# Expert matrices and bias rows of the last layer: held in SBUF and copied by ScalarE and GpSimd, bias rows through the SP queue

## Chip, cores and metric

The kernel runs on one core of one Trainium2 chip. The metric is device time in microseconds (us) of one execution, lower is better.

## What is computed

128 graphs of 64 nodes with 256 features pass through two layers, each of a graph step and a mixture of experts, with row norms between them and residual sums. The first mixture sends every token to 2 of 8 experts (gated FFN, 256 to 512 to 256). The second layer is what the change touches: three graph convolutions, then one expert of 16 per whole graph.

```python
# last layer, per graph (x is the normed input, adj its 64x64 adjacency)
x = relu(adj @ (x @ W1) + b1)
x = relu(adj @ (x @ W2) + b2)
x3 = adj @ (x @ W3) + b3 + residual
n3 = norm(x3)
scores = softmax(mean_over_nodes(n3) @ Wg + bg)      # 16 experts
e = argmax(scores)                                   # one per graph
out = x3 + scores[e] * (n3 @ We[e] + be[e])          # We[e]: 256x256, be[e]: 256
```

## The kernel before

The program is written engine by engine, with semaphores by hand; each engine's instructions stand in program order and nothing reorders them. Tokens lie in 64 tiles of 128 rows (two graphs each); four tiles make a group, so there are 16 groups of eight graphs. Three stages follow one another: stage A (first graph layer and routing, up to about 300 us), stage F (142 items of 128 rows through the first layer's experts, three float32r passes per product, up to about 1022 us) and stage C (the last layer, 16 groups).

Stage C is pipelined over three groups. In the body for step n each engine works on g = n, on gp = n-1 and gl = n-2, and prepares g1 = n+1. The names that the steps below touch:

- TensorE, `stage_c` (L1370): `layer1(g)`, `graph_expert(gl,0)`, `support2(g)`, `graph_expert(gl,1)`, `n3_transposes(gp)`, `aggregate2(g)`, `support3(g,0)`, `graph_logits(gp)`, `support3(g,1)`, `aggregate1(g1)`, `spread_gate(gp)`, `aggregate3(g)`. `graph_expert` (L1366) multiplies the rows of four graphs by `wsel`, the matrices of their experts, into bank 6 or 7.
- VectorE, `stage_c` (L1839): `stats_x3(gp)` (L1419), `finish(gl,0)` (L1827, L1833: add the bias rows `beg`, scale by the gate, add x3), `add_x2(g1)` (L1690), `stats_x2(g1)`, `finish(gl,1)`, `graph_sum(gp)` (L1784), `graph_gate(gp)` (L1798 to L1811), `lo_agg1(g1,0)` (L1757), `take_gate(gp)` (L1819, L1820), `add_x3(g,0)` (L1765), `lo_agg1(g1,1)`, `add_x3(g,1)` (L1765, L1771). `graph_gate` writes `picked` (L1807), the expert number of each of the eight graphs, on eight partitions. `take_gate` writes `expert` (L1820), the same numbers spread over 128 partitions by a small product on TensorE (`spread_gate`, L1354).
- GpSimd, `stage_c` (L759): four small instructions that turn statistics into scale and shift (`rsqrt`, L587 to L593) for gp, four indirect DMAs (`gather_y`, L743), the same four small instructions for g1 (`norm2`), four more of `gather_y`, then `gather_be(gp)`: four indirect DMAs (L752) that fetch a bias row per token by `expert`.
- SyncE (SP), which only issues DMAs, `stage_c` (L552): adjacency of g1, rows of x1 of group n+2, the store of gl's output, then `load_wsel(gp,0)` and `load_wsel(gp,1)`: for each of eight graphs it reads `picked` into a register (L548) and loads that expert's matrix, 256 KB, from HBM into `wsel` (L549).
- ScalarE, `stage_c` (L1020): `relu1(g)` (L991), `norm_x3(gp)` (L835), `copy_s2(g)`, `copy_n3T(gp)`, `relu2(g)`, `norm_x2(g1)`, `exp_lg(gp)` (L1018), `copy_s3(g,0)`, `copy_s3(g,1)` (L1006), `hi_agg1(g1)` (L987).

`beg` has one buffer, so the rows of group n may be fetched only when group n-1 is finished; `wsel` has one buffer too, in halves of two tiles.

W1 of the last layer is used as a rounded part and a remainder, `gw1_hi` (ScalarE, L936) and `gw1_lo` (VectorE, L1743); both are made during the stages before, into tiles of their own.

Of the kernel before, what the change touches and what calls it, by code (L numbers as in the profile page):

```python
# [30 lines left out]
P = 128  # L31
# [67 lines left out]
def program(nc, x, adjT, maskT, wqkT, wv, wg0, bg0, w1, w3, w2, gw, gbT, gb3, wg1, bg1, we, be, const, out):  # L99
    ctx = ExitStack()  # L100
    with ctx:
# [3 lines left out]
        def sem(name):  # L105
            return ctx.enter_context(nc.semaphore(name))
# [11 lines left out]
        work = sb("work", [P, 21504])  # L118
# [8 lines left out]
        mp = sb("mp", [P, KD, D])  # L127
        wv_sb = sb("wv_sb", [P, KD, D])
# [3 lines left out]
        gw1_hi = sb("gw1_hi", [P, KD, D], F32R)  # L132
        gw1_lo = sb("gw1_lo", [P, KD, D], F32R)
# [43 lines left out]
        hT = c(KD * GT * P, "p (k n) -> p k n", k=KD)  # L177
        sup = c(GT * D, "p (j n) -> p j n", j=GT)
        hsum = c(GT * D, "p (j n) -> p j n", j=GT)
        x3 = c(2 * GT * D, "p (s j n) -> p s j n", s=2, j=GT)  # L180
        n3T = c(GT * KD * P, "p (j k n) -> p j k n", j=GT, k=KD)
        wsel = c(GT * 2 * KD * D, "p (j b k n) -> p j b k n", j=GT, b=2, k=KD)
        beg = c(GT * D, "p (j n) -> p j n", j=GT)
        outc = c(GT * D, "p (j n) -> p j n", j=GT)
        agg_hi = w_hi[:, 0:KD * GT * P].rearrange("p (k n) -> p k n", k=KD)
        agg_lo = w_lo[:, 0:KD * GT * P].rearrange("p (k n) -> p k n", k=KD)
        assert c.at <= 21504
# [7 lines left out]
        w_raw = [Carve(stage_a_end + w * KD * F0)(KD * F0) for w in range(3)]  # L195
# [23 lines left out]
        r_a = sb("r_a", [P, HT, E0])  # L219
        r_b = sb("r_b", [P, HT, E0])  # L220
        r_c = sb("r_c", [P, HT, E0])
        r_p = sb("r_p", [P, HT, E0])
        pick = sb("pick", [P, 2, HT, E0])
        both = sb("both", [P, HT, E0])
# [27 lines left out]
        spread = sb("spread", [2 * GT, 2, GT])  # L252
        gate = sb("gate", [P, 2, GT])
        expert = sb("expert", [P, 2, GT], I32)
# [87 lines left out]
        wsel_in = [sem(f"wsel_in{pair}") for pair in range(2)]  # L342
# [23 lines left out]
        y3_mm = sem("y3_mm")  # L366
        y3_read = sem("y3_read")
        x3_done = sem("x3_done")
# [14 lines left out]
        expert_ready = sem("expert_ready")  # L383
# [18 lines left out]
        GATE_STEPS, EXP_AFTER = 10, 3  # L402
# [8 lines left out]
        def _(sp):  # L411
# [116 lines left out]
            looped(sp, FI + 5, X2_AT + 10, stage_f(1, 1))  # L528
# [5 lines left out]
            def store_out(g):  # L534
                sp.wait_ge(out_done, g.n + 1)
                sp.dma_start(tokens4(out, g.n), outc).then_inc(out_out, 16)

            def load_wsel(g, pair):

                if pair == 0:  # L540
                    sp.wait_ge(picked_ready, g.n + 1)
                    sp.sem_inc(sp_held, 1)
                wait(sp, out_mm, 2 * g.n - 1 + pair)
                sp.sem_inc(sp_held, 1)
                for j in (2 * pair, 2 * pair + 1):
                    for b in range(2):
                        row = 2 * j + b
                        e = sp.value_load(picked[row:row + 1, g.slot, 0:1], min_val=0, max_val=E1 - 1)  # L548
                        sp.dma_start(wsel[:, j, b], we[ds(e, 1), :, :].rearrange("e (k p) n -> p (e k) n", p=P)  # L549
                                     ).then_inc(wsel_in[pair], 16)  # L550

            def stage_c(nxt2, nxt, prev, last):  # L552
                def body(h, par):
# [6 lines left out]
                    if prev:  # L560
                        load_wsel(At(h, par, -1), 0)
                        load_wsel(At(h, par, -1), 1)
# [16 lines left out]
        def _(pool):  # L579
# [166 lines left out]
            def gather_be(g):  # L746

                pool.wait_ge(expert_ready, g.n + 1)
                wait(pool, out_done, g.n)
                pool.sem_inc(pool_held, 1)  # L750
                for j in range(GT):
# [7 lines left out]
            def stage_c(nxt2, nxt, prev, part=0):  # L759
                def body(h, par):  # L760
# [8 lines left out]
                    if prev:  # L769
                        gather_be(At(h, par, -1))  # L770
# [15 lines left out]
            norm2(At(0, 0))  # L786
            straight(0, 1, stage_c(True, True, False))
# [9 lines left out]
        def _(act):  # L797
# [132 lines left out]
            for s in range(2):  # L930
# [4 lines left out]
            act.wait_ge(consts_in, 16 * CONSTS)  # L935
            act.activation(gw1_hi.rearrange("p k n -> p (k n)"), gw_sb[:, 0].rearrange("p k n -> p (k n)"),  # L936
                           ACT.Copy).then_inc(gw1_hi_ready, 1)

# [40 lines left out]

            norm_x2(At(0, 0))  # L980
            for s in range(2):
                act.wait_ge(scattered[s], 2 * GT * 16 * GROUPS // 2)
# [32 lines left out]

            def exp_lg(g):
# [3 lines left out]
            def stage_c(nxt, cur, prev):  # L1020
                def body(h, par):
                    g1, g, gp = (At(h, par, d) for d in (1, 0, -1))
# [18 lines left out]
                    if cur:  # L1041
                        copy_s3(g, 0)
                        copy_s3(g, 1)
# [4 lines left out]

            hi_agg1(At(0, 0), 0)
            hi_agg1(At(0, 0), 1)  # L1050
            straight(0, 1, stage_c(True, True, False))
            straight(1, 4, stage_c(True, True, True))
            looped(act, 4, GROUPS - 2, stage_c(True, True, True))
            straight(GROUPS - 2, GROUPS - 1, stage_c(True, True, True))
            straight(GROUPS - 1, GROUPS, stage_c(False, True, True))
            straight(GROUPS, GROUPS + 1, stage_c(False, False, True))
# [3 lines left out]
        def _(pe):  # L1060
# [272 lines left out]
            def n3_transposes(g):  # L1333
                for pair in range(2):
                    pe.wait_ge(n3_done, g.n + 1)
                    wait(pe, n3T_ready, 2 * g.n - 2 + pair + 1)
                    wait(pe, expert_ready, g.n)
# [13 lines left out]
            def spread_gate(g):  # L1351

                pe.wait_ge(spread_done, g.n + 1)
                pe.matmul(bank[4][:, E1:E1 + 2 * GT], const_of("half_of", 2 * GT),  # L1354
                          spread[:, :, :].rearrange("g a j -> g (a j)"), start=True, stop=True
                          ).then_inc(spread_mm, 1)

            def graph_expert(g, pair):

                pe.wait_ge(wsel_in[pair], 4 * 16 * (g.n + 1))  # L1360
                wait(pe, ysum_done, 2 * (g.n - 1) + pair + 1)
                for j in range(2):
                    for k in range(KD):
                        for b in range(2):
                            half = slice(b * NODES, (b + 1) * NODES)
                            mm = pe.matmul(bank[6 + pair][half, j * D:(j + 1) * D], n3T[:, 2 * pair + j, k, half],  # L1366
                                           wsel[:, 2 * pair + j, b, k], start=(k == 0), stop=(k == KD - 1))
# [29 lines left out]

            pe.wait_ge(gw1_ready, 1)
            aggregate1(At(0, 0))
# [12 lines left out]
        def _(dve):  # L1412
# [310 lines left out]
            def stage_f(first, second, third):  # L1723
                def body(h, par):
# [6 lines left out]
                    if third:  # L1731
# [10 lines left out]
            dve.wait_ge(gw1_hi_ready, 1)  # L1742
            dve.tensor_tensor(gw1_lo.rearrange("p k n -> p (k n)"), gw_sb[:, 0].rearrange("p k n -> p (k n)"),  # L1743
                              gw1_hi.bitcast(F32).rearrange("p k n -> p (k n)"), ALU.subtract
                              ).then_inc(gw1_ready, 1)
# [14 lines left out]
            def add_x3(g, pair):  # L1760
                rows = slice(2 * pair, 2 * pair + 2)
                dve.wait_ge(y3_mm, 2 * g.n + pair + 1)
                if pair == 0:
                    wait(dve, x3_done, g.n)
                dve.tensor_tensor(hsum[:, rows], bank[2 + pair].rearrange("p (j n) -> p j n", j=2),  # L1765
                                  gb3_sb[:, :].unsqueeze(1).to_broadcast([P, 2, D]), ALU.add
                                  ).then_inc(y3_read, 1)
                if pair == 1:
                    dve.wait_ge(y3_read, 2 * g.n + 2)
                    wait(dve, out_done, g.n - 1)  # L1770
                    dve.tensor_tensor(x3[:, g.slot].rearrange("p j n -> p (j n)"),  # L1771
                                      hsum.rearrange("p j n -> p (j n)"),
# [16 lines left out]
            def graph_gate(g):  # L1789
# [20 lines left out]
                link(dve.tensor_scalar(spread[:, 0], const_of("own_tile", 2 * GT), lg_s[:, 3:4], None, ALU.mult))  # L1810
                link(dve.tensor_scalar(spread[:, 1], const_of("own_tile", 2 * GT), lg_s[:, 1:2], None, ALU.mult))  # L1811
# [140 lines left out]
```

## Time and profile before

| | us |
|---|---|
| median of 3 runs | 1479.81 (1479.66 to 1487.85) |
| the profiled execution's own time | 1472.8 |
| its span, first to last instruction | 1471.1 |
| TensorE busy | 1302.7 |
| VectorE busy | 755.7 |
| ScalarE busy | 578.0 |
| GpSimd busy | 647.6 |

PE stands for TensorE's matmuls, DVE for VectorE, ACT for ScalarE, POOL for GpSimd, SPq for SP's queue. An instruction's row gives its start in the span, how long it took, engine, line, operation, output and inputs; in square brackets stands how long the engine had been idle before it and who released it. Lines are those of the kernel before.

### The profile page before, as it was taken

What the parts mean: (1) busy time and instruction counts of PE and PEld (TensorE: products, weight loads), DVE (VectorE), ACT (ScalarE), POOL (GpSimd) and SP (SyncE); (2) the same over time, 40 slices, a digit from 0 to 9 for tenths busy, and PEclk for the clock granted to TensorE, in tenths of its full rate; (3) what the DMA queues carried; (4) which work ended last, traced back from release to release, by engine and by line L of the source; (5) the groups of instructions that cost most, each with busy time, mean ns of one, the idle gap of its engine ahead of it and who ended that gap; (6) DMA issues with size and microseconds to landing.
All of it is one profiled execution on the core that took longest, in us unless ns stands there. A gap on an engine that the chain in (4) does not pass through costs nothing.

```text
span 1471.1 us, 29273 instructions
## 1 busy us (share of the span) xinstructions
PE 1302.7 (89%) x7700; PEld 1102.6 (75%) x7701; DVE 755.7 (51%) x2079; ACT 578.0 (39%) x1193; POOL 647.6 (44%) x791
## 2 busy tenths in 40 slices
PE   6999888369998999999999999999887898878783
PEld 5888777348887888888888888888766666666561
DVE  2666764564443344444445444444557676666553
ACT  4877656223222232323322323233544444443340
POOL 2443147746777762541330233100565656555421
PEclk9999989579999999999999999999999999999996
DMA  8374344436666654643432443211365756667545
GB/s 266 115 224 154 104 158 161 147 115 186 199 207 217 228 186 139 182 131 100 136 116 81 144 143 96 68 57 34 103 182 173 202 180 197 190 167 192 150 119 153
DMA packets 182623, 224.49 MB, mean 153 GB/s; under 512 B 33584, under 2 KB 155312, under 8 KB 182576
## 3 DMA queue, kind: packets, MB, share of 16 engines
q1 hardware_dynamic: 140080, 121.16, 26.3%
q0 software_dynamic: 42496, 102.79, 23.9%
q8 instruction: 19, 0.31, 0.1%
q14 instruction: 28, 0.23, 0.0%
HBM read 159.40 MB, written 64.49 MB: 152 GB/s over the span
## 4 chain that ended last, share of the span: by engine, by line
PE 45%; DVE 7%; DMA 6%; issue 4%; POOL 3%; SPq 2%; ACT 1%; DVEq 0%; POOLq 0%
PE bank L1203 32%; DMA work<-in_be,expert 4%; PE bank L1227 3%; DMA work<-in_we 2%; PE bank L1321 2%; DVE work L1690 2%; POOL work L752 2%; PE bank L1195 2%; PE bank L1366 2%; PE bank L1269 1%; SPq L548 1%; PE bank L1294 1%; DVE st L1419 1%; SPq L549 1%; DVE work L1827 1%
## 5 line engine op out<-in xcount | busy, mean ns | idle before, releaser
L947 ACT ACTIVATE hsT_hi<-bank 128x512 fp32r<-128x512 f32 x142 | 85.0, 598 | 398.3 <-PE bank L1227 398.3
L1715 DVE TENSOR_TENSOR work<-bank,work 128x512 f32<-128x512 f32 x142 | 98.2, 692 | 196.2 <-ACT work L942 101.3
L1203 PE MATMUL bank<-w_hi,xsT_hi 128*128 x568 | 190.8, 417 | 0.0
L1203 PE MATMUL bank<-w_lo,xsT_hi 128*128 x568 | 179.0, 397 | 0.0
L1203 PE MATMUL bank<-w_hi,xsT_lo 128*128 x568 | 176.3, 392 | 0.0
L1708 DVE TENSOR_TENSOR hsT_lo<-bank,hsT_hi 128x512 fp32r<-128x512 f32 x142 | 98.2, 692 | 102.8 <-ACT hsT_hi L947 102.8
L617 POOL DMA_INDIRECT xs_dram<-xg,slot_now x128 | 126.4, 987 | 51.7 <-issue 33.0
L743 POOL DMA_INDIRECT work<-ys_dram,slot_now x128 | 126.0, 984 | 46.8 <-issue 33.5
L587 POOL TENSOR_TENSOR ve<-mv,cst 128x4 f32<-128x4 f32 x64 | 13.4, 209 | 295.9 <-DVE mv L1425 295.1
L639 POOL DMA_DIRECT2D w_hi<-in_w x48 | 35.8, 763 | 226.7 <-PE bank L1203 226.7
L646 POOL TENSOR_TENSOR w_lo<-work,w_hi 128x1024 fp32r<-128x1024 f32 x48 | 113.7, 2385 | 43.5 <-DMA w_hi<-in_w 23.7
L1203 PEld LDWEIGHTS bank<-w_hi,xsT_lo 128*128 128x128 f32 x568 | 107.3, 189 | 25.4
L1203 PEld LDWEIGHTS bank<-w_lo,xsT_hi 128*128 128x128 f32 x568 | 107.7, 190 | 24.8
L835 ACT ACTIVATE work<-work,shift,rstd 128x256 f32<-128x256 f32 x192 | 99.3, 589 | 65.6 <-POOL shift L593 65.6
L942 ACT ACTIVATE work<-bank 128x512 f32<-128x512 f32 x142 | 85.0, 599 | 100.8 <-PE bank L1203 100.8
L1721 DVE COPY work<-bank 128x256 f32<-128x256 f32 x142 | 60.3, 425 | 99.0 <-PE bank L1203 99.0
L1366 PE MATMUL bank<-work 128*64 128x256 f32 x512 | 70.3, 422 | 42.0 <-DMA work<-in_we 41.2
L1203 PEld LDWEIGHTS bank<-w_hi,xsT_hi 128*128 128x128 f32 x568 | 97.3, 191 | 11.8
L752 POOL DMA_INDIRECT work<-in_be,expert x64 | 67.4, 1053 | 77.7 <-DVE expert L1820 61.4
L1227 PE MATMUL bank<-cst,work 128*128 128x128 f32 x568 | 86.2, 275 | 13.4 <-POOLq L650 11.6
L1203 PEld LDWEIGHTS bank<-w_hi,hsT_hi 128*128 128x128 f32 x568 | 86.7, 189 | 14.9 <-issue 4.0
L1419 DVE BATCH_NORM_STATS2 st<-work 128x6 f32<-128x256 f32 x256 | 89.6, 411 | 11.7 <-DMA wv_sb<-in_wv 8.7
(176 smaller groups left out, 2659.3 us busy)
## 6 DMA issues: line engine op xcount, KB each, us to landing
work<-in_we SPq DMA_DIRECT2D x128, 256.0 KB, 4.3
work<-in_w POOLq DMA_DIRECT2D x48, 512.0 KB, 5.2
w_hi<-in_w POOLq DMA_DIRECT2D x48, 512.0 KB, 6.3
work<-xs_dram SPq DMA_DIRECT2D x142, 128.0 KB
ys_dram<-work SPq DMA_DIRECT2D x142, 128.0 KB
work<-in_x SPq DMA_DIRECT2D x16, 512.0 KB, 3.9
x_dram<-work SPq DMA_DIRECT2D x16, 512.0 KB, 3.0
n_dram<-work SPq DMA_DIRECT2D x16, 512.0 KB, 3.3
```

The lines of the kernel that those rows point to most:

```text
L617: pool.indirect_dma_start(xs_dram[part], IndirectOffsetOnAxis(ap=at, axis=0), xg[:, q.slot, j], None).then_inc(scattered[q.slot], 16)
L646: pool.tensor_tensor(in_ring(w_lo, w, slot), w_raw[w], in_ring(w_hi, w, slot).bitcast(F32), ALU.subtract).then_inc(lo_done, 1)
L743: pool.indirect_dma_start(yg[:, g.slot, j, c], None, ys_dram[part], IndirectOffsetOnAxis(ap=at, axis=0)).then_inc(yg_in[g.slot], 16)
L752: pool.indirect_dma_start(beg[:, j], None, be, IndirectOffsetOnAxis(ap=expert[:, g.slot, j:j + 1].bitcast(U32), axis=0)).then_inc(beg_in[g ...
L835: return [act.activation(dst[:, j], src[:, j], ACT.Identity, scale=rstd[:, j:j + 1], bias=shift[:, j:j + 1]) for j in range(GT)]
L942: act.activation(g_sb[:, i.slot], bank[2 + i.slot][:, :], ACT.Gelu).then_inc(gelu_done, 1)
L1203: mm = pe.matmul(to, a[:, k * P:(k + 1) * P], w[:, ds(w_columns + k * n, n)], start=(a is hi and w is w_hi and k == 0), stop=(a is lo and ...
L1227: mm = pe.transpose(bank[0][:, k * P:(k + 1) * P], h_sb[:, i.slot, k * P:(k + 1) * P], ident)
L1366: mm = pe.matmul(bank[6 + pair][half, j * D:(j + 1) * D], n3T[:, 2 * pair + j, k, half], wsel[:, 2 * pair + j, b, k], start=(k == 0), stop ...
L1419: ins = dve.bn_stats(st[:, j], src[:, j])
L1708: dve.tensor_tensor(hsT_lo[:, i.slot], bank[0][:, :], hsT_hi[:, i.slot].bitcast(F32), ALU.subtract).then_inc(hsT_ready, 1)
L1715: dve.tensor_tensor(h_sb[:, i.slot], bank[4 + i.slot][:, :], g_sb[:, i.slot], ALU.mult).then_inc(h_done, 1)
```

## The change

All 16 expert matrices (4 MB) are loaded once, into a new SBUF tile `we_sb`, by 16 DMAs on the SP queue, one after each of items 60 to 75 of stage F. In stage C the matrices of a group's eight graphs are copied from `we_sb` to `wsel` by engines: those of tiles 0 and 1 by ScalarE, those of tiles 2 and 3 by GpSimd, each with the expert number read from `picked` into a register. The bias rows are fetched by the SP queue, one DMA per graph that repeats one row over 64 partitions; GpSimd's four indirect DMAs and the tile `expert` are gone, and `spread_gate` carries the gate alone. The third bias is added by VectorE straight into `x3`, and `finish` works in place in `beg` and `x3`, which is stored from there. To make room, tiles of stage C take over memory of earlier stages (`hT` and `beg` that of the routing, `sup` that of stage A, `gw1_hi` and `gw1_lo` that of stage F's weights); so `gw1_hi` and `gw1_lo` are now made after the last item of stage F.

```diff
@@ SP, stage F
-            looped(sp, FI + 5, X2_AT + 10, stage_f(1, 1))
+            def load_we(h, par):
+                e = 2 * h + par - (FI + 5)
+                sp.dma_start(we_sb[:, ds(e * (KD * D), KD * D)].rearrange("p (k n) -> p k n", k=KD),
+                             we[ds(e, 1), :, :].rearrange("e (k p) n -> p (e k) n", p=P)).then_inc(we_in, 16)
+            def stage_f_we(h, par):
+                stage_f(1, 1)(h, par)
+                load_we(h, par)
+            looped(sp, FI + 5, FI + 5 + E1, stage_f_we)
+            looped(sp, FI + 5 + E1, X2_AT + 10, stage_f(1, 1))
@@ SP, stage C: load_wsel(gp, 0), load_wsel(gp, 1) become load_be(gp)
-                        sp.dma_start(wsel[:, j, b], we[ds(e, 1), :, :].rearrange("e (k p) n -> p (e k) n", p=P)
-                                     ).then_inc(wsel_in[pair], 16)
+            def load_be(g):
+                wait(sp, out_done, g.n)
+                sp.sem_inc(sp_held, 1)
+                sp.wait_ge(picked_ready, g.n + 1)
+                sp.sem_inc(sp_held, 1)
+                for j in range(GT):
                     for b in range(2):
                         row = 2 * j + b
                         e = sp.value_load(picked[row:row + 1, g.slot, 0:1], min_val=0, max_val=E1 - 1)
+                        sp.dma_start(beg[b * NODES:(b + 1) * NODES, j],
+                                     be[ds(e, 1), :].rearrange("e n -> (e n)").partition_broadcast(NODES)
+                                     ).then_inc(beg_in[g.slot], 16)
@@ GpSimd, stage C: gather_be(gp) becomes take_we(gp, 2), take_we(gp, 3)
-                    pool.indirect_dma_start(beg[:, j], None, be,
-                                            IndirectOffsetOnAxis(ap=expert[:, g.slot, j:j + 1].bitcast(U32),
-                                                                 axis=0)).then_inc(beg_in[g.slot], 16)
+            def take_we(g, j):
+                pool.wait_ge(picked_ready, g.n + 1)
+                pool.sem_inc(pool_held, 1)
+                wait(pool, out_mm, 2 * g.n)
+                pool.sem_inc(pool_held, 1)
+                for b in range(2):
+                    row = 2 * j + b
+                    e = pool.value_load(picked[row:row + 1, g.slot, 0:1], min_val=0, max_val=E1 - 1)
+                    pool.tensor_copy(wsel[:, j, b], we_sb[:, ds(e * (KD * D), KD * D)]).then_inc(wsel1_ready, 1)
@@ ScalarE, stage C (its take_we waits for out_mm 2*g.n-1+j//2 and copies with act.activation(..., ACT.Copy))
+                    if last:
+                        take_we(gl, 1)
                     if cur:
                         relu1(g, 0)
...
                         copy_s3(g, 0)
+                    if prev:
+                        take_we(gp, 0)
+                    if cur:
                         copy_s3(g, 1)
@@ TensorE
-            pe.wait_ge(gw1_ready, 1)
             aggregate1(At(0, 0))
+            pe.wait_ge(gw1_ready, 1)
...
-                pe.wait_ge(wsel_in[pair], 4 * 16 * (g.n + 1))
+                pe.wait_ge((wsel_ready, wsel1_ready)[pair], 4 * g.n + 4)
@@ VectorE
             def add_x3(g, pair):
+                if pair == 0:
+                    wait(dve, out_out, 16 * (g.n - 1))
...
-                dve.tensor_copy(gate[:, g.slot], bank[4][:, E1:E1 + GT])
-                dve.tensor_copy(expert[:, g.slot], bank[4][:, E1 + GT:E1 + 2 * GT]).then_inc(expert_ready, 1)
+                dve.tensor_copy(gate[:, g.slot], bank[4][:, E1:E1 + GT]).then_inc(gate_taken, 1)
...
-                    dve.wait_ge(beg_in[g.slot], GT * 16 * (g.used + 1))
-                    wait(dve, out_out, 16 * g.n)
+                    dve.wait_ge(beg_in[g.slot], 2 * GT * 16 * (g.used + 1))
+                    dve.wait_ge(gate_taken, g.n + 1)
```

How the instructions stand now, at three places of a step in stage C. SP's queue, from the adjacency of g1 to the first of eight reads of `picked` with its DMA (`x_dram` is x1, `in_we` the matrices, `in_be` the bias rows, `route` the memory that holds `beg`). Before:

```order
L429 DMA work<-in_adjT 64x4x64 x2
L511 DMA xg<-x_dram 128x4x256
L536 DMA out<-work 128x4x256
L548 TENSOR_LOAD picked
L548 ISA x2
L549 ISA
L549 DMA work<-in_we 128x2x256
```

After:

```order
L429 DMA work<-in_adjT 64x4x64 x2
L511 DMA xg<-x_dram 128x4x256
L547 DMA out<-work 128x4x256
L558 TENSOR_LOAD picked
L558 ISA x2
L559 ISA
L559 DMA route<-in_be 64x256
```

The queue's order is unchanged; each of its eight register reads now feeds a DMA of 64 rows of 1 KB in place of one of 256 rows.

GpSimd, from the four small instructions for g1 to the end of a step. Before:

```order
L587 TENSOR_TENSOR ve<-mv,cst 128x4
L589 TENSOR_TENSOR rstd<-ve,cst 128x4
L591 TENSOR_TENSOR shift<-mv,rstd 128x4
L593 TENSOR_TENSOR shift<-shift,cst 128x4
L743 DMA work<-ys_dram,slot_now 128x256 x4
L752 DMA work<-in_be,expert 128x256 x4
```

After, up to the second of four copies:

```order
L601 TENSOR_TENSOR shift<-mv,rstd 128x4
L603 TENSOR_TENSOR shift<-shift,cst 128x4
L753 DMA work<-ys_dram,slot_now 128x256 x4
L764 TENSOR_LOAD picked
L764 ISA x2
L765 ISA
L765 COPY work<-work 128x512
L764 TENSOR_LOAD picked
L764 ISA x2
L765 ISA
L765 COPY work<-work 128x512
```

Where four indirect DMAs stood there are now four register reads, each with a copy of 128x512.

ScalarE, from `exp_lg` over `copy_s3` to `hi_agg1`. Before:

```order
L835 ACTIVATE work<-work,shift,rstd 128x256 x4
L1018 ACTIVATE lg_e,lg_s<-lg_k 8x16
L1006 ACTIVATE work<-bank 128x512 x2
L987 ACTIVATE w_hi<-bank 128x512 x2
L991 ACTIVATE work<-bank,gbT_sb 128x512 x2
```

After:

```order
L1045 ACTIVATE lg_e,lg_s<-lg_k 8x16
L1021 ACTIVATE att<-bank 128x512
L1039 TENSOR_LOAD picked
L1039 ISA x2
L1040 ISA
L1040 ACTIVATE work<-work 128x512
L1039 TENSOR_LOAD picked
L1039 ISA x2
L1040 ISA
L1040 ACTIVATE work<-work 128x512
L1021 ACTIVATE att<-bank 128x512
L1002 ACTIVATE w_hi<-bank 128x512 x2
```

Two register reads and two copies now stand between the two halves of `copy_s3`, ahead of `hi_agg1`; the other two (of the group before) stand between `hi_agg1` and `relu1`.

## Rows read from the trace of the kernel before

**Rows 1.** Busy time in two stretches: stretch, its length, busy PE, PEld, DVE, ACT, POOL (instructions), granted clock, DMA share, GB/s

```profile
640.00:680.00 40.00, 40.00 (x251) 35.88 (x250) 17.80 (x33) 11.78 (x24) 11.60 (x9) 1.00 0.43 131
...
1200.00:1300.00 100.00, 87.61 (x511) 66.85 (x512) 64.67 (x195) 44.99 (x86) 59.53 (x83) 0.97 0.64 189
```

**Rows 2.** The chain that ended last, stage C: start, duration, what

```profile
1074.72 0.70 DVE work L1827
...
1275.64 5.90 DMA work<-in_be,expert
```

**Rows 3.** Timeline of DVE in stage C: start, duration, line, operation [idle before, releaser]

```profile
1065.40 1.23 DVE L1771 TENSOR_TENSOR work<-work 128x1024 f32<-128x1024 f32 x1
...
1242.48 0.14 DVE L1807 CAST picked<-lg_s 8x1 int32<-8x1 f32 x1
...
1254.98 0.69 DVE L1827 TENSOR_TENSOR work<-bank,work 128x512 f32<-128x512 f32 x1 [3.79 <-DMA work<-in_be,expert]
...
1266.51 0.14 DVE L1807 CAST picked<-lg_s 8x1 int32<-8x1 f32 x1
...
1269.15 0.15 DVE L1820 CAST expert<-bank 128x4 int32<-128x4 f32 x1
...
1281.65 0.69 DVE L1827 TENSOR_TENSOR work<-bank,work 128x512 f32<-128x512 f32 x1 [6.18 <-DMA work<-in_be,expert]
...
1419.46 0.69 DVE L1827 TENSOR_TENSOR work<-bank,work 128x512 f32<-128x512 f32 x1 [4.96 <-issue]
...
1466.08 0.69 DVE L1827 TENSOR_TENSOR work<-bank,work 128x512 f32<-128x512 f32 x1 [1.66 <-PE bank L1366]
```

**Rows 4.** Timeline of SP's queue: the first and the last of a group's eight issues

```profile
1243.60 0.39 SPq L549 DMA_DIRECT2D work<-in_we  x1
...
1251.61 0.37 SPq L549 DMA_DIRECT2D work<-in_we  x1
```

**Rows 5.** Issue to landing of L549 (256 KB), then of L429 (64 KB)

```profile
DMA to landing us min/median/max: 2.6/4.3/7.7
...
DMA to landing us min/median/max: 2.2/3.5/10.5
```

**Rows 6.** Timeline of POOL in stage C

```profile
1065.51 1.93 POOL L752 DMA_INDIRECT work<-in_be,expert  x1 [0.30 <-issue]
...
1251.30 0.22 POOL L587 TENSOR_TENSOR ve<-mv,cst 128x4 f32<-128x4 f32 x1
...
1262.09 0.20 POOL L587 TENSOR_TENSOR ve<-mv,cst 128x4 f32<-128x4 f32 x1 [3.01 <-DVE mv L1425]
...
1268.24 0.94 POOL L743 DMA_INDIRECT work<-ys_dram,slot_now  x1 [0.30 <-issue]
...
1275.64 0.95 POOL L752 DMA_INDIRECT work<-in_be,expert  x1 [0.30 <-issue]
```

**Rows 7.** Groups of instructions nearest to the copies: line, engine, shapes, count | busy, mean ns

```profile
L936 ACT ACTIVATE gw_hi<-gw_sb 128x512 fp32r<-128x512 f32 x1 | 0.6, 629 | 0.0
...
L646 POOL TENSOR_TENSOR w_lo<-work,w_hi 128x1024 fp32r<-128x1024 f32 x48 | 113.7, 2385 | 43.5 <-DMA w_hi<-in_w 23.7 <-issue 19.8
...
L580 POOL MEMSET work<- 128x1024 f32 x1 | 1.0, 952 | 0.3 <-POOLq L1921 0.3
```

**Rows 8.** Timeline of PE over one group (aggregate3 to aggregate3)

```profile
1244.88 1.99 PE L1328 MATMUL bank<-work 128*128 128x256 f32 x8
1246.80 0.50 PE L1280 MATMUL bank<-w_hi,gw_hi 128*128 128x512 f32 x1
...
1250.72 1.95 PE L1366 MATMUL bank<-work 128*64 128x256 f32 x16 [0.86 <-DMA work<-in_we]
...
1264.74 0.26 PE L1347 MATMUL bank<-wg_sb,m_T 128*8 128x16 f32 x4 [1.15 <-DVE m_T L1784]
...
1268.94 1.99 PE L1328 MATMUL bank<-work 128*128 128x256 f32 x8
```

**Rows 9.** Timeline of ACT, the second half of copy_s3

```profile
1242.89 0.60 ACT L1006 ACTIVATE work<-bank 128x512 f32<-128x512 f32 x1 [0.49 <-PE bank L1321]
```

More of the change, by code:

```diff
@@ L193, in program @@
         y_sb = c(2 * D, "p (s n) -> p s n", s=2)
-        w_raw = [Carve(stage_a_end + w * KD * F0)(KD * F0) for w in range(3)]
+        w_raw = [Carve(at)(KD * F0) for at in (stage_a_end, stage_a_end + KD * F0, we_end)]
+        assert stage_a_end + 2 * KD * F0 <= we_at and we_end + KD * F0 <= 25600
         shift1 = sb("shift1", [P, GT])
@@ L217, in program @@
         logit = sb("logit", [P, TILES, E0])
[L219 to L224, printed above, removed]
+        r_a, r_b, r_c, r_p, both = (
+            route[:, n * HT * E0:(n + 1) * HT * E0].rearrange("p (t e) -> p t e", e=E0) for n in range(5))
+        pick = route[:, 5 * HT * E0:7 * HT * E0].rearrange("p (c t e) -> p c t e", c=2, e=E0)
         top = sb("top", [P, 2, HT])
@@ L341, in program @@
         gw1_ready = sem("gw1_ready")
-        wsel_in = [sem(f"wsel_in{pair}") for pair in range(2)]
+        we_in = sem("we_in")
+        wsel_ready = sem("wsel_ready")
+        wsel1_ready = sem("wsel1_ready")
         x1c_in = sem("x1c_in")
@@ L535, in store_out @@
                 sp.wait_ge(out_done, g.n + 1)
[L536 to L543, printed above, removed]
+                sp.dma_start(tokens4(out, g.n), x3[:, g.slot]).then_inc(out_out, 16)
+            def load_be(g):
+                wait(sp, out_done, g.n)
                 sp.sem_inc(sp_held, 1)
-                for j in (2 * pair, 2 * pair + 1):
+                sp.wait_ge(picked_ready, g.n + 1)
+                sp.sem_inc(sp_held, 1)
+                for j in range(GT):
                     for b in range(2):
@@ L1014, in copy_n3T, with take_we @@
                                bank[4 + pair][:, :], ACT.Copy).then_inc(n3T_ready, 1)
+            def take_we(g, j):
+                act.wait_ge(picked_ready, g.n + 1)
+                act.sem_inc(act_held, 1)
+                wait(act, out_mm, 2 * g.n - 1 + j // 2)
+                act.sem_inc(act_held, 1)
+                for b in range(2):
+                    row = 2 * j + b
+                    e = act.value_load(picked[row:row + 1, g.slot, 0:1], min_val=0, max_val=E1 - 1)
+                    act.activation(wsel[:, j, b], we_sb[:, ds(e * (KD * D), KD * D)], ACT.Copy
+                                   ).then_inc(wsel_ready, 1)
             def exp_lg(g):
@@ L1366, in graph_expert @@
                             mm = pe.matmul(bank[6 + pair][half, j * D:(j + 1) * D], n3T[:, 2 * pair + j, k, half],
-                                           wsel[:, 2 * pair + j, b, k], start=(k == 0), stop=(k == KD - 1))
+                                           wsel[:, 2 * pair + j, b, k * D:(k + 1) * D], start=(k == 0), stop=(k == KD - 1))
                 mm.then_inc(out_mm, 1)
@@ L1870, in _ @@
                 dve.wait_ge(scattered[s], 2 * GT * 16 * GROUPS // 2)
+            dve.wait_ge(gw1_hi_ready, 1)
+            dve.tensor_tensor(gw1_lo.rearrange("p k n -> p (k n)"), gw_sb[:, 0].rearrange("p k n -> p (k n)"),
+                              gw1_hi.bitcast(F32).rearrange("p k n -> p (k n)"), ALU.subtract
+                              ).then_inc(gw1_ready, 1)
             lo_agg1(At(0, 0), 0)
```

106 lines of the change are left out of this document (48 added, 58 removed).

## Prediction

> **What bounds the kernel now.** I read first the busy shares by stage, then the chain that ended last, then the timelines of one group of stage C, engine by engine. In stage F TensorE has no idle time [rows 1]: 40.00 of 40.00 us, so nothing there can be gained, only lost. In stage C it is busy 88 of 100 us, and no other engine is full. So stage C waits in a circle, and the chain shows where: again and again a DMA of bias rows ends, and VectorE's `finish` (L1827) starts [rows 2]. The reader is to see in VectorE's timeline that the period from `finish` to `finish` is 1281.65 - 1254.98 = 26.67 us and that the bias rows close it [rows 3]. Step by step:
>
> - `finish` of one group to the end of `picked` (L1807), through `add_x2`, the second `finish`, `graph_sum`, the logits and the gate: 1266.51 + 0.14 - 1254.98 = 11.67 us, VectorE nearly without a pause.
> - `picked` to the end of `expert` (L1820), which goes through TensorE: 1269.15 + 0.15 - 1266.65 = 2.65 us.
> - `expert` to the start of GpSimd's fourth gather (L752): 1275.64 - 1269.30 = 6.34 us [rows 3, 6].
> - that start to the next `finish`: 6.01 us, of which 5.90 is the DMA [rows 2].
>
> The sum is 26.67 us. The first `finish` stands at 1074.72 [rows 2], the one 13 groups later at 1419.46 [rows 3]: 344.74 / 13 = 26.52 us on average, so the one circle stands for all. TensorE's waits for the expert matrices lie inside it (0.86 us in rows 8) and end before the bias rows do.
>
> **The change part by part.**
>
> *Bias rows by SP (the term that counts).* The detour through TensorE and GpSimd (2.65 + 6.34 us) goes. SP starts as soon as `picked` is there, and its other condition, the group before being finished, is met by then, since `finish(gl,1)` stands ahead of the gate on VectorE. Its first DMA was issued 1243.60 - 1242.62 = 0.98 us after `picked`, the eighth at 1251.61 [rows 3, 4], that is 8.99 us after `picked`; the queue's instructions keep their number and order, so I take 8.99 again. The landing of a 64 KB bias DMA is not in the trace. From below it is 2.2 us, the fastest 64 KB DMA of this queue; from above 5.9, the gather that it replaces [rows 2, 5]. I take 2.6, the fastest of the matrix loads [rows 5], since the 2 MB of matrices per group that shared the DMA engines are gone from stage C. With 0.11 us from landing to `finish` (6.01 - 5.90) the new circle is 11.67 + 8.99 + 2.6 + 0.11 = 23.37 us, 3.15 less than 26.52. The group ahead of the first `finish` goes through the same chain, so 14 groups gain: 44.1 us.
>
> The Trainium skill ("DMA: Bandwidth & Descriptors", Anatomy of one DMA) puts a DMA at about 2.0 us plus its bytes over 436 GB/s, fitted on GpSimd's path, which for 64 KB gives an estimate of 2.15 us. By that the circle would be 22.92 us and the gain 6 us larger. The trace's own fastest, 2.2 us, nearly agrees, but the median of those rows is 3.5, so I stay at 2.6.
>
> *Matrices by copies.* TensorE's waits for `in_we` go; what is late next is asked of both copying engines. ScalarE: one 128x512 copy took 0.629 us [rows 7], a register read on SP (1251.61 - 1243.60) / 7 - 0.37 = 0.77 us [rows 4]; I bound the pair by 0.63 (read hidden) and 1.40 (read in full) and take 1.40, as the reads stand one behind the other. Two pairs, 2.80 us after `picked` at 1242.62, end at 1245.42, so the second half of `copy_s3` starts 2.53 us later than 1242.89 [rows 9]. Queued behind it are `hi_agg1`, then VectorE's `lo_agg1` and `add_x3`, and for these `layer1` on TensorE waits. Two `hi_agg1` and the copy itself, 3 x 0.6 us [rows 9], end at 1247.22 against the start of `layer1` at 1246.80 [rows 8]: 0.42 late at least, 2.53 at most; I take 1.3, since VectorE's first `add_x3` must follow `lo_agg1`. TensorE's own period is 1268.94 - 1244.88 = 24.06 less its two long waits, 0.86 and 1.15: 22.05 us [rows 8]. With 1.3 it is 23.35, a tie with the circle. The other two pairs lie in ScalarE's idle time ahead of `relu1`.
>
> GpSimd: its work in a group runs from 1251.30 to 1268.24 + 0.94, less 3.01 idle: 14.87 us [rows 6], without the gathers of bias rows. Added are four register reads and four copies. A copy costs between 0.48 (half of the 1024-column memset) and 1.19 us (half of the two-input subtraction) [rows 7]; I take 0.8, in the middle. 14.87 + 4 x (0.77 + 0.8) = 21.2 us, below the circle, hence nothing. One of its instructions, begun during VectorE's two-input add (L1771, 1.23 us), took 1.93 us in place of 0.95 [rows 3, 6]. With one such hold the sum is 22.4; at the upper end 23.9, which would cost 13 x 0.6 = 8 us.
>
> The Trainium skill ("SBUF — State Buffer", SBUF: two separate sides) says that VectorE with two SBUF inputs and GpSimd exclude each other from a shared port pair for whole instructions, which speaks against copies on GpSimd. The stretched row agrees. By the rule alone each of the four copies could be held or could hold `add_x3`; that is the third rival below.
>
> *Smaller edits.* In the last two groups no `layer1` hides the second matrix load; VectorE's second `finish` waits 1.66 us for it [rows 3]; twice: 3.3 us gained. `gw1_hi` and `gw1_lo` move onto the start of stage C: one subtraction on VectorE ahead of `layer1`, about as long as ScalarE's 0.63 us [rows 7]: 0.6 us lost; `aggregate1` covers ScalarE's half. The wait of `add_x3` for the store of two groups ago, the dropped `expert` copy and the in-place `finish` lie in the 8.99 + 2.6 us in which VectorE waits anyway: nothing. The 16 loads in stage F go behind row loads that are issued two items ahead; DMA share there is 0.43 [rows 1]; I take nothing. If that cover fails, each costs its landing, 2.6 us.
>
> **Sum.** -44.1 - 3.3 + 0.6 = -46.8 us. The profiled execution took 1472.8 us, so 1426.0; the median of the runs shown is 7.0 us above that execution, so the forecast is 1433.
>
> **Rivals.**
>
> 1. *ScalarE is late.* If the whole 2.53 us reach TensorE, its period is 24.6 us and decides; the gain is 14 x 1.9 + 2.7 = 29 us: about 1450. For it: the copies stand ahead of `hi_agg1`, for which `layer1` waits. Against it: `aggregate3` fills most of that time.
> 2. *The bias rows land no sooner.* At 5.9 us the circle is 26.67, as now; only the tail gains: about 1479. For it: SP's 64 KB DMAs had a median of 3.5 us [rows 5]. Against it: those ran beside the matrix loads.
> 3. *GpSimd becomes the bound, and the kernel slower.* Place: the four copies ahead of `rsqrt(gp)`, for which `norm_x3` and the transposes wait. It lengthens the period from 23.37 us on and makes the kernel slower from a copy of (26.52 - 14.87) / 4 - 0.77 = 2.14 us. If every copy costs 1.19 and is held once for 1.23, GpSimd's sum is 14.87 + 4 x 3.19 = 27.6, and 30.6 with the idle 3.01 us, which waits for statistics and may stay. In the middle, 29.1: 13 x 2.6 - 2.7 = +31 us, about 1511. Against it: only one two-input add falls into that time.
> 4. *The loads do not hide in stage F.* 16 x 2.6 = 42 us eat the gain: about 1475. The change then doesn't do what it says, as the traffic has only moved. Against it: two items lead.
> 5. *TensorE alone decides.* Bias rows at once and ScalarE in time: 22.05 us, 14 x 4.47 + 2.7 = 65 us: about 1414.
>
> **How the numbers follow.** Forecast 0.58, rival 1 0.14, rival 2 0.12, rival 3 0.06, rival 4 0.05, rival 5 0.05. A measurement of this kernel tells a change from none at about 1% (15 us). Faster by more: forecast and rivals 1 and 5, 0.77. Within: rivals 2 and 4, 0.17. Slower: rival 3, 0.06. The range from 1412 to 1475 takes in all but rivals 2 and 3; the bounds of the landing (1427 at 2.2 us) and of GpSimd's copy (1441) lie inside.
>
> **What would show it.** In the profile after, `finish` to `finish` should be 23 to 24 us, and still wait for bias rows, now from SP: 9 us from `picked` to the eighth issue, then about 2.6. TensorE should have no wait for `in_we`. If the period is shorter and TensorE has no wait, the landing was overrated; if TensorE waits at `layer1` for ScalarE or VectorE, it is rival 1; GpSimd without idle time, rival 3; gaps at the row transposes of stage F, rival 4. The prediction is wrong at its root if `finish` stops waiting for bias rows and the period yet stays above 25 us.

## The result, and the profile after

The changed kernel takes 1435.01 us, median of 4 runs (1433.93 to 1436.62); the kernel before took 1481.23 beside it (1479.66 to 1487.85). The ratio is 0.968, 95% interval 0.965 to 0.971: faster by 3.2%. The forecast was 1433, with a range from 1412 to 1475.

| | before | after |
|---|---|---|
| profiled execution, us | 1472.8 | 1434.2 |
| its span, us | 1471.1 | 1432.3 |
| first `finish`, us from the span's start | 1074.72 | 1074.32 |
| 13 groups on | 1419.46 | 1385.19 |
| period from `finish` to `finish`, us | 26.52 | 23.91 |
| from there to the end, us | 51.64 | 47.11 |

Of the 38.8 us between the two spans, 33.9 lie in the 13 periods, 4.5 in the last two groups and 0.4 ahead of the first `finish`.

VectorE's timeline after; `finish` is L1854 now, `picked` L1836 (the columns are those of rows 3):

```profile
1074.32 0.69 DVE L1854 TENSOR_TENSOR route<-bank,route 128x512 f32<-128x512 f32 x1 [2.09 <-issue]
...
1194.10 0.69 DVE L1854 TENSOR_TENSOR route<-bank,route 128x512 f32<-128x512 f32 x1 [1.82 <-issue]
...
1205.62 0.14 DVE L1836 CAST picked<-lg_s 8x1 int32<-8x1 f32 x1
...
1218.01 0.69 DVE L1854 TENSOR_TENSOR route<-bank,route 128x512 f32<-128x512 f32 x1 [3.16 <-DMA route<-in_be]
...
1385.19 0.69 DVE L1854 TENSOR_TENSOR route<-bank,route 128x512 f32<-128x512 f32 x1 [3.32 <-issue]
```

SP's queue in the group before and in the same group (eight issues in one row), and the landing of L559, the bias rows:

```profile
1182.82 9.20 SPq L559 DMA_DIRECT2D route<-in_be  x8
...
1206.58 9.39 SPq L559 DMA_DIRECT2D route<-in_be  x8
```

```profile
L559 SPq DMA_DIRECT2D route<-in_be x128: 476/477/558, 1062.9 to 1423.2; - x128
...
DMA to landing us min/median/max: 2.5/2.5/3.1
```

The circle that the prediction named is still there, and it still closes with the bias rows. From `finish` (1194.10) to the end of `picked` (1205.76) are 11.66 us, to SP's first issue 0.82, from the first issue to the start of the eighth 9.39 - 0.48 = 8.91, from there to the next `finish` 2.52. The sum is 23.91, which is also the mean of the 13 periods. Where a `finish` row says `issue`, the profile names no releaser, but there, too, the landing ends last: ahead of the `finish` at 1194.10 the eighth issue starts at 1182.82 + 9.20 - 0.48 = 1191.54, and 2.5 us later is 1194.04. In all 13 turns the eighth row has landed less than 0.1 us before `finish` starts.

What the copies cost, on ScalarE (L1040; the second half of `copy_s3` is L1021) and on GpSimd (L765), in the same group:

```profile
1206.66 1.29 ACT L1040 ACTIVATE work<-work 128x512 f32 x2 [0.78 <-issue]
1207.85 0.58 ACT L1021 ACTIVATE att<-bank 128x512 f32<-128x512 f32 x1
```

```profile
1208.18 2.27 POOL L765 COPY work<-work 128x512 f32 x4
1214.94 0.20 POOL L597 TENSOR_TENSOR ve<-mv,cst 128x4 f32<-128x4 f32 x1 [4.48 <-DVE mv L1460]
```

Only the first register read is seen (0.78 us of idle time); the engine then runs two copies in 1.29 us, so the second read passes beside the first copy. GpSimd does four in 2.27 us, one every 0.57, and then has 4.48 us to spare.

TensorE, its first `layer1` and one group; then its waits over the 13 periods (total, times, longest):

```profile
1024.56 1.95 PE L1305 MATMUL bank<-work 128*128 128x128 f32 x16
1027.95 0.50 PE L1316 MATMUL bank<-w_hi 128*128 128x512 f32 x1 [1.45 <-DVE w_lo L1896]
...
1210.36 0.50 PE L1316 MATMUL bank<-w_hi 128*128 128x512 f32 x1 [0.30 <-DVE work L1796]
...
1227.76 0.26 PE L1383 MATMUL bank<-wg_sb,m_T 128*8 128x16 f32 x4 [1.80 <-DVE m_T L1813]
1227.95 3.62 PE L1357 MATMUL bank<-gw_sb,route 128*128 128x256 f32 x8
```

```profile
PE bank L1383 <- DVE m_T L1813: 15.5, 13, 2.2
PE bank L1316 <- DVE work L1796: 3.0, 8, 0.6
PE bank L1357 <- ACT route L1016: 2.5, 13, 0.2
```

No wait for expert matrices is left. TensorE waits in each group for the graph sums (L1813), which stand behind `finish` on VectorE: it is held up by the circle; these waits are not what closes it.

Busy time in two stretches, to be read against rows 1:

```profile
640.00:680.00 40.00, 40.00 (x253) 35.92 (x252) 17.61 (x34) 11.78 (x24) 11.83 (x10) 1.00 0.62 193
1200.00:1300.00 100.00, 93.40 (x545) 71.38 (x544) 69.97 (x205) 57.10 (x110) 59.06 (x90) 0.97 0.40 119
```

In stage F the sixteen loads raise the DMA share from 0.43 to 0.62 and TensorE stays full. In stage C the share falls from 0.64 to 0.40.

### The profile page after: what moved, and what is told of

The parts are those of the page before. It is cut to its first block, busy times and chain, and to the rows that moved or that the text cites. A ratio compares the mean times of both kernels' runs of the same rounds, so it can differ in the third digit from the quotient of the medians.

```text
span 1432.3 us, 29954 instructions
## 1 busy us (share of the span) xinstructions
PE 1299.0 (91%) x7700; PEld 1101.9 (77%) x7701; DVE 749.4 (52%) x2047; ACT 611.3 (43%) x1257; POOL 619.6 (43%) x791
## 4 chain that ended last, share of the span: by engine, by line
PE 46%; DVE 9%; issue 4%; SPq 4%; DMA 2%; POOL 1%; ACT 1%; DVEq 0%; ACTq 0%; POOLq 0%
PE bank L1239 32%; PE bank L1263 3%; DVE work L1725 3%; SPq L559 2%; PE bank L1357 2%; SPq L558 2%; PE bank L1231 2%; DVE st L1454 1%; PE bank L1401 1%; DVE route L1854 1%; DVE m_T L1813 1%; DMA route<-in_be 1%; PE bank L1305 1%; PE bank L1364 1%; DVE work L1857 1%
## 5 line engine op out<-in xcount | busy, mean ns | idle before, releaser
L753 POOL DMA_INDIRECT work<-ys_dram,slot_now x128 | 129.5, 1012 | 47.6 <-issue 30.2
L1239 PEld LDWEIGHTS bank<-w_hi,xsT_lo 128*128 128x128 f32 x568 | 107.5, 189 | 25.5
L1239 PE MATMUL bank<-w_hi,hsT_hi 128*128 x568 | 90.5, 282 | 2.7 <-DVE hsT_lo L1743 2.7
L1239 PE MATMUL bank<-w_hi,hsT_lo 128*128 x568 | 91.4, 283 | 0.0
```

The lines of the kernel that those rows point to most:

```text
L753: pool.indirect_dma_start(yg[:, g.slot, j, c], None, ys_dram[part], IndirectOffsetOnAxis(ap=at, axis=0)).then_inc(yg_in[g.slot], 16)
L1239: mm = pe.matmul(to, a[:, k * P:(k + 1) * P], w[:, ds(w_columns + k * n, n)], start=(a is hi and w is w_hi and k == 0), stop=(a is lo and ...
```

## The experiments

The theory (A): the group's period is the circle `finish`, `picked`, eight issues of SP, landing, `finish`. The rivals: the matrices' traffic is what counted (B), TensorE needed the matrices on chip (C), TensorE is the bound already (D), GpSimd's copies become the bound (E). Periods are means over 13 groups, read as in the table above. Experiments 1 to 4 ran on one chip and 5 to 8 on another, each beside the kernel before (medians 1478.57 and 1483.45 us there), so versions are best compared by their ratio to it.

**1. The bias rows fetched as before, the copies kept.**

```diff
@@ SP
-                    if prev:
-                        load_be(At(h, par, -1))
@@ GpSimd
+                        gather_be(At(h, par, -1))
                         take_we(At(h, par, -1), 2)
...
@@ VectorE, take_gate
+                dve.tensor_copy(expert[:, g.slot], bank[4][:, E1 + GT:E1 + 2 * GT]).then_inc(expert_ready, 1)
```

> The changed kernel with the bias rows fetched as before (expert numbers spread by TensorE, four indirect DMAs of GpSimd ahead of its copies); the matrices are still copied on chip. Theory A (the detour through TensorE and GpSimd is what the change took out of the circle): the circle is again 11.67 + 2.65 + 6.34 + landing, with the landing nearer to 5.9 than to 2.5: 25.5 to 26.5 us, so 1457 to 1472. Rival B (the matrices' DMA traffic was what made the bias rows late, the queue that fetches them matters little): the landing falls to about 2.5, the circle to 23.3, and the time stays at 1425 to 1437.

Measured: 1457.49 us (1454.48 to 1458.65), ratio to the kernel before 0.985 (0.982 to 0.988). The period is (1406.84 - 1080.16) / 13 = 25.13 us. One turn, then the landing of the gathers here (L761) and in the kernel before (L752):

```profile
1204.09 0.69 DVE L1868 TENSOR_TENSOR route<-bank,route 128x512 f32<-128x512 f32 x1 [3.03 <-issue]
...
1215.62 0.14 DVE L1847 CAST picked<-lg_s 8x1 int32<-8x1 f32 x1
...
1219.63 0.15 DVE L1860 CAST expert<-bank 128x4 int32<-128x4 f32 x1
...
1228.73 0.69 DVE L1868 TENSOR_TENSOR route<-bank,route 128x512 f32<-128x512 f32 x1 [3.51 <-DMA route<-in_be,expert]
```

```profile
DMA to landing us min/median/max: 3.1/3.7/4.7
```

```profile
DMA to landing us min/median/max: 3.7/5.5/7.3
```

The time is at the lower edge of theory A and 20 us above rival B, but the period lies below A's 25.5 to 26.5 us, and the landing is nearer to 2.5 than to 5.9. So B is half right: the same gathers landed in 5.5 us (median) before and land in 3.7 here. Of what this version keeps of the change, the matrices' traffic is what bears on the DMA engines in stage C; that it alone does this was not tried apart. The change without the rows by SP is worth some 1.4 us a period, the rows by SP another 1.2.

**2. The copies replaced by loads from HBM, the bias rows kept with SP.**

```diff
-                    act.activation(wsel[:, j, b], we_sb[:, ds(e * (KD * D), KD * D)], ACT.Copy
-                                   ).then_inc(wsel_ready, 1)
+                    act.dma_start(wsel[:, j, b].rearrange("p (k n) -> p k n", k=KD),
+                                  we[ds(e, 1), :, :].rearrange("e (k p) n -> p (e k) n", p=P)).then_inc(wsel_ready, 16)
```

(GpSimd's copy likewise.)

> The changed kernel with each copy replaced, at the same place of the same engine, by a DMA of that expert's matrix from HBM, 256 KB, issued by ScalarE's and GpSimd's queues; the bias rows stay with SP. Theory A (the eight bias-row issues of SP and their landing close the circle): the issues stay, only the landing grows from 2.5 to at most 5.9 beside the matrices: 24 to 27 us, 1437 to 1475, and finish still waits for bias rows. Rival B (traffic): 26.5 us or more, 1470 to 1480. Rival C (matrices on chip are what TensorE needed): TensorE waits for in_we by 2 us or more in each group.

Measured: 1511.53 us (1509.58 to 1518.27), ratio 1.023 (1.019 to 1.027): slower than the kernel before, and above every expectation. The period is (1451.20 - 1077.60) / 13 = 28.74 us. The landing of the bias rows, and TensorE's wait over the steps between 1060 and 1400:

```profile
DMA to landing us min/median/max: 2.5/4.7/6.9
```

```profile
PE bank L1402 <- DMA work<-in_we: 50.4, 12, 5.5
```

`finish` no longer waits for bias rows but for the expert product, and that for the matrices, 50.4 / 12 = 4.2 us each time: rival C. The matrices are issued here by ScalarE and GpSimd at the places of the copies, partly later than SP issued them before, so the time is not that of "the rows by SP alone". What can be read is the landing: SP's rows take 4.7 us beside the matrices' traffic and 2.5 without it.

**3. The bias rows counted in halves.**

```diff
-                                     ).then_inc(beg_in[g.slot], 16)
+                                     ).then_inc(beg_in[j // 2], 16)
...
+                dve.wait_ge(beg_in[pair], GT * 16 * (g.n + 1))
                 if pair == 0:
-                    dve.wait_ge(beg_in[g.slot], 2 * GT * 16 * (g.used + 1))
                     dve.wait_ge(gate_taken, g.n + 1)
```

> The changed kernel with one semaphore for the bias rows of tiles 0 and 1 and one for those of tiles 2 and 3, so that the first finish waits for four of SP's eight issues. Theory A: the circle loses 4 x 1.26 = 5.0 us and is 18.9, so TensorE's own 22.0 to 22.4 decides; 13 x 1.5 to 1.9 us and up to 10 us in the last two groups go: 1400 to 1411. Rival D (TensorE with its waits is the bound already at 23.9, the bias rows only end at the same time): only the last two groups gain, 1425 to 1432.

Measured: 1412.61 us (1411.77 to 1412.77), ratio 0.955 (0.952 to 0.958). The period is (1363.81 - 1076.71) / 13 = 22.08 us, against the 22.05 that rows 8 gave for TensorE alone. VectorE and TensorE in it:

```profile
1209.47 0.69 DVE L1854 TENSOR_TENSOR route<-bank,route 128x512 f32<-128x512 f32 x1 [0.56 <-PE bank L1401]
...
1231.54 0.69 DVE L1854 TENSOR_TENSOR route<-bank,route 128x512 f32<-128x512 f32 x1 [0.70 <-PE bank L1401]
```

```profile
1219.87 0.26 PE L1383 MATMUL bank<-wg_sb,m_T 128*8 128x16 f32 x4
1220.06 1.99 PE L1357 MATMUL bank<-gw_sb,route 128*128 128x256 f32 x8
```

With the circle cut by four issues, `finish` waits for TensorE's product (L1401) and TensorE waits for the graph sums no more. That is theory A, and D falls: its time was 1425 or more. The time is 1.6 us above the range given for A, and the reason is the last two groups, where up to 10 us were expected: from the last `finish` of the periods to the end are 1411.1 - 1363.81 = 47.29 us, as in the changed kernel (47.11).

**4. Each of SP's register reads done twice.**

```diff
+                        sp.value_load(picked[row:row + 1, g.slot, 0:1], min_val=0, max_val=E1 - 1)
                         e = sp.value_load(picked[row:row + 1, g.slot, 0:1], min_val=0, max_val=E1 - 1)
```

> The changed kernel with each of SP's eight register reads of the expert number done twice in a row. Theory A: a read is 0.78 us that nothing hides; 8 more in a circle make it 23.9 + 6.2 = 30.1 us, 15 times: 1435 + 94 = 1529. Rival D: as much of it as TensorE's work covers is free: below 1500. If the second read overlaps the first: below 1450.

Measured: 1508.49 us (2 runs, 1507.44 and 1509.53), ratio 1.020 (1.016 to 1.024). The period is (1453.59 - 1082.81) / 13 = 28.52 us, 4.61 more than after. SP's eight issues:

```profile
1210.51 13.10 SPq L560 DMA_DIRECT2D route<-in_be  x8
```

They last 13.10 us in place of 9.39: seven more reads between them, 3.71 / 7 = 0.53 us each, and one more ahead of the first. 8 x 0.53 = 4.2 us of the 4.61 are the reads. The time lies between the two expectations, 1529 for A and below 1500 for D. The step was too large in the expectation, since a read that follows a read costs 0.53 and not 0.78; that it goes into the period undiminished is what theory A says. The circle is not clean here, though: in 4 of the 13 turns the profile names TensorE's expert product (L1402) as what `finish` waited for last.

**5. Halves, and all eight reads ahead of the eight DMAs.**

```diff
+                es = [sp.value_load(picked[row:row + 1, g.slot, 0:1], min_val=0, max_val=E1 - 1)
+                      for row in range(2 * GT)]
...
-                        e = sp.value_load(picked[row:row + 1, g.slot, 0:1], min_val=0, max_val=E1 - 1)
+                        e = es[2 * j + b]
```

> The kernel with the bias rows in halves, and all eight register reads of a group done ahead of the eight DMAs. Where the reads overlap each other, eight issues last some 8 x 0.53 + 8 x 0.48 = 8.1 us in place of 9.4 (0.53 is what a second read in a row added in the run with reads done twice), but the first four land later: 8 x 0.53 + 4 x 0.48 against 4 x 1.27, that is 6.2 against 5.1 us. Theory A: in the steady part TensorE decides, the first four have over 3 us to spare, no change; in the last two groups the second finish waits for the eighth row, 1.3 us less each: 1409 to 1412. If a read cost its full 0.80 us here too, no change within 1 us.

Measured: 1410.67 us (1407.94 to 1411.58), ratio 0.950 (0.948 to 0.953); period 22.10 us. VectorE's `picked`, and SP:

```profile
1196.65 0.14 DVE L1837 CAST picked<-lg_s 8x1 int32<-8x1 f32 x1
```

```profile
1201.60 5.15 SPq L560 DMA_DIRECT2D route<-in_be  x8
```

The first issue comes 1201.60 - 1196.79 = 4.81 us after `picked`, the last starts 9.48 us after it, against 0.82 + 8.91 = 9.73 in the changed kernel. So the reads take turns, and the order of reads and DMAs moves the eighth row by a quarter of a microsecond only. Without a read between them the issues are (5.15 - 0.48) / 7 = 0.67 us apart, not the 0.48 of the expectation; the 0.19 us beside the DMA itself had been counted as part of a read. The period is that of experiment 3, as expected; the 1.3 us expected in each of the last two groups did not come (1408.1 - 1360.85 = 47.25 us from the last `finish` to the end).

**6. Halves, and all eight copies on GpSimd.**

```diff
@@ ScalarE: take_we(gl, 1) and take_we(gp, 0) go; GpSimd:
-                        take_we(At(h, par, -1), 2)
-                        take_we(At(h, par, -1), 3)
+                        for j in range(GT):
+                            take_we(At(h, par, -1), j)
```

> The kernel with the bias rows in halves, and all eight copies of a group on GpSimd, none on ScalarE. Theory A: GpSimd's work grows by 4 x 0.57 + some 0.8 us of reads and it has 4.6 us idle ahead of rsqrt, so it stays hidden; layer1's wait of 0.3 us for VectorE, which waits for ScalarE, goes: 1406 to 1413. Rival E (GpSimd's copies hold VectorE's two-input adds or are held by them, and GpSimd becomes the bound): more than 1420.

Measured: 1411.59 us (1406.15 to 1416.29), ratio 0.952 (0.949 to 0.955); the period in the profile is 21.80 us. GpSimd's eight copies, and their durations over all groups (minimum, median, longest, in ns); then the two-input add on VectorE that falls among them, in the same group and over all groups:

```profile
1198.90 5.50 POOL L765 COPY work<-work 128x512 f32 x8
1205.05 0.19 POOL L597 TENSOR_TENSOR ve<-mv,cst 128x4 f32<-128x4 f32 x1 [0.65 <-DVE mv L1456]
```

```profile
L765 POOL COPY work<-work x128: 603/608/1615, 1066.9 to 1393.4; 128x512 f32 x128
```

```profile
1201.60 1.23 DVE L1796 TENSOR_TENSOR work<-work 128x1024 f32<-128x1024 f32 x1
```

```profile
L1796 DVE TENSOR_TENSOR work<-work x16: 1224/1285/2348, 1048.3 to 1373.2; 128x1024 f32<-128x1024 f32 x16
```

Rival E falls: GpSimd still ends 0.65 us before its next statistics. Eight copies at 0.61 would be 4.9 us; one of them is stretched, to 1.6 us, beside the add. In this group the add keeps its 1.23 us, but over the 16 groups it takes up to 2.35 us, where in the changed kernel none took more than 1.23: the hold goes both ways. That agrees with the Trainium skill ("SBUF — State Buffer", SBUF: two separate sides), by which a VectorE instruction with two SBUF inputs and a GpSimd instruction exclude each other for a whole instruction. The price here is about 1 us a group on GpSimd, which has time to spare, and up to 1.1 us on VectorE in some groups; the mean period is no longer for it than in experiment 3.

**7. The kernel before, once more.**

> The kernel before once more, for its profile: the period from finish to finish was 26.52 us on average in the first profile (25.1 to 28.0), in an execution of 1472.8 us; if the median of some 1480 comes from stage C, the period here is 26.5 to 27.1 and the landing of the gathers of bias rows above 5.5 us.

Measured: 1477.94 us in one execution; the period is (1422.50 - 1077.16) / 13 = 26.56 us, and the gathers land in 5.5 us (median), both as in the first profile. Its span is 4.7 us longer than the first: 2.4 of them lie ahead of the first `finish` 1.7 behind the last of the 13 periods and 0.6 in the periods. So little of what sets these two executions apart is in the steady part of stage C; where the executions of 1480 us and more lose the rest was not seen in a profile.

**8. Halves, reads first, ScalarE's first two copies behind `hi_agg1`.**

```diff
-                    if prev:
-                        take_we(gp, 0)
                     if cur:
                         copy_s3(g, 1)
                     if nxt:
                         hi_agg1(g1, 0)
                         hi_agg1(g1, 1)
+                    if prev:
+                        take_we(gp, 0)
```

> The kernel with the bias rows in halves, all eight register reads ahead of the DMAs, and ScalarE's first two copies moved behind hi_agg1. Theory A: layer1's wait of 0.3 us per group goes and the last two groups gain 1 to 3 us: 1403 to 1411. If the copies then come too late for the first expert product, TensorE waits at in L1401 and the time is above 1413.

Measured: 1405.78 us (1402.49 to 1406.83), ratio 0.947 (0.945 to 0.950); the period is (1354.22 - 1071.26) / 13 = 21.77 us. TensorE's wait at `layer1` in experiment 5 over its 13 periods (total, times, longest), then all that it waits for here:

```profile
PE bank L1317 <- DVE work L1797: 4.6, 13, 0.7
```

```profile
PE bank L1358 <- ACT route L1017: 2.5, 13, 0.2
```

Against experiment 5, which differs in this edit alone and ran on the same chip, the period is 0.33 us shorter: the wait of `layer1`, 4.6 / 13 = 0.35 us. This is the fastest version of the study, some 30 us below the changed kernel; TensorE is busy 98.9 of 100 us in stage C (1200 to 1300 us), so little is left there for other engines to give.

## Why the prediction was right, and which terms were off

- *The bound.* The circle and its steps were right; the period was forecast at 23.37 us and measured at 23.91. `finish` to `picked`: 11.67 forecast, 11.66 measured.
- *SP's eight issues.* This is the term that was too small: 8.99 us from `picked` to the eighth issue were taken over from rows 4, 9.73 were measured. The claim "the queue's instructions keep their number and order, so I take 8.99 again" failed on the DMA itself: issuing one that repeats a row over 64 partitions takes 0.477 us against 0.37 to 0.39 for a matrix in rows 4, and the step from one issue to the next is 8.91 / 7 = 1.27 us in place of 1.14. The landing, 0.19 us shorter than forecast, took some of this back; the 0.54 us that are left of the period are 7 us over 13 periods.
- *The landing.* 2.6 us from the fastest matrix load was close: 2.5 at the median, 2.52 from the last issue to `finish` against 2.71 forecast. The estimate from the Trainium skill ("DMA: Bandwidth & Descriptors", Anatomy of one DMA), 2.15 us, was low by 0.35.
- *Where the gain comes from.* The forecast's own sum has 8.99 us from `picked` to the last issue on both sides, so its whole gain is in the landing. The text of the forecast calls the detour through TensorE and GpSimd the term that counts; this step failed, though the sum did not need it: from `picked` to the last issue the path did not get shorter but longer, by 0.74 us. Four medians show it: gather beside the matrices 5.5 us, gather without them 3.7 (experiment 1), SP beside them 4.7 (experiment 2), SP without 2.5. Taking the traffic away is worth 1.8 to 2.2 us, changing the queue 0.8 to 1.2.
- *ScalarE.* `layer1` was taken to be 1.3 us late; it is 0.30 late in the group shown, and 0.33 a group is what it costs when TensorE is the bound (experiments 5 and 8). The upper bound of 2.53 assumed that reads and copies stand one behind the other; the second read passes beside the first copy. Rival 1 is out.
- *GpSimd.* A copy was put at 0.8 us and a read at 0.77; four copies with their reads took 2.27 us in place of 6.3. The 0.77 also holds the address work of a DMA (experiment 5). "Nothing" was right by a wide margin, and rival 3 is out even with eight copies (experiment 6).
- *Stage F.* TensorE's work there, from the first transposes to the last products, lasts 1024.56 - 310.57 = 713.99 us after and 1022.42 - 308.10 = 714.32 before: the loads hide, rival 4 is out.
- *The smaller edits on VectorE.* The forecast lets VectorE wait through the whole of the 8.99 + 2.6 us; in the group shown it idles for two parts of it only, 2.87 us for ScalarE's `hi_agg1` and 3.16 for the bias rows. That was room enough: `finish` to `picked` did not change.
- *Start and tail.* For `gw1_hi` and `gw1_lo`, 0.6 us was forecast; the first `layer1` waits 1.45 us where it waited 0.69 before, 0.76 more. It starts 2.9 us later all the same, because stage F began 2.5 us later; it began between 308.1 and 314.7 us in the ten profiles of this study, so that is not the change's. The last two groups gained 4.5 us against 3.3.
- *The sum.* The span shrank by 38.8 us where 46.8 was forecast: 7.1 from the 13 periods and 2.3 from the later start were missing, 1.2 more came from the tail and 0.1 from the group ahead of the first `finish`. The time came out at 1435 against 1433 because the other end was off as well: the 7.0 us by which the median of before lay above its profiled execution were carried over, and the changed kernel's median lies only 0.8 above its own. The kernel before varies by 15 us from one execution to another (1472.8 to 1487.85), the changed one by 2.7. An error of 8 us and one of 6 us the other way nearly cancelled: the circle was foreseen, but that the time came within 2 us was luck.
- *Rival 5* gave TensorE's own period as 22.05 us; experiment 3 measured 22.08 once the circle was cut. Its time, 1414, is within 2 us of the 1412.6 measured there.

## What to carry to other kernels

Where a period is a circle through several engines, write it out in steps that add up to it; then ask of each wait how much of what it waits for the first consumer needs: two semaphores for one saved another 20 us or so here. A change that takes traffic away from the DMA engines can pay in the landing of the small DMAs on the critical path, and here that was most of its worth. When a DMA is replaced, take its issue time anew, too: it was 0.477 us for one shape here and 0.37 for another on the same queue, and a queue that issues eight of them in a row shows it eight times.

## What the runs showed of the hardware

On SP a register read adds 0.60 us from one DMA issue to the next (1.27 with it, 0.67 without it in experiment 5), and 0.53 behind another read (experiment 4). On ScalarE only the first of a pair of reads is seen, on GpSimd, whose copies follow a gather, none: the others pass beside the work that runs. On SP reads and issues add up: 8 x 0.60 + 7 x 0.67 = 9.49 us, against the 9.48 from `picked` to the eighth issue in experiment 5.

TensorE's granted clock was low behind some of the short waits: after its 1.80 us for the graph sums, the eight products of L1357 took 3.62 us, where without the wait they took 1.99 (experiment 3). The stretch between them and the same stretch in experiment 3:

```profile
1227.80:1231.50 3.70, 3.70 (x13) 2.95 (x14) 1.65 (x10) 2.88 (x8) 2.79 (x4) 0.55 0.64 200
```

```profile
1219.80:1222.00 2.20, 2.20 (x15) 1.80 (x15) 1.56 (x10) 2.20 (x7) 1.89 (x2) 1.00 0.58 189
```

The clock is 0.55 in the first, near the lower of its two levels (1.2 GHz), and 1.00 in the second, the upper one (2.4 GHz). A wait alone does not decide it, as another group of the changed kernel shows, with nearly the same wait and the short duration:

```profile
1371.05 0.26 PE L1383 MATMUL bank<-wg_sb,m_T 128*8 128x16 f32 x4 [1.70 <-DVE m_T L1813]
1371.23 1.99 PE L1357 MATMUL bank<-gw_sb,route 128*128 128x256 f32 x8
```

What else does is open. In the changed kernel VectorE's circle was the longer one, so the slow products did not set the period.
